# Graph attention with residual and layer norm: part of the turned mask added by GpSimd instead of TensorE, and the next graph's stack transfers issued in its first chunk

### What does this kernel compute?

```python
feats = einsum('bnf,hfo->bhno', x, kernel)
f_self = einsum('bnf,hfd->hbnd', x, attention_kernel)
f_other = einsum('bnf,hfd->hbdn', x, attention_kernel_2)
scores = einsum('hbnd,hbdm->hbnm', f_self, f_other)
masked = adj * scores
masked = where(masked >= 0, masked, 0.2 * masked) / sqrt(16)
masked = masked + where(adj == 0, -1e9, 0)
attn = softmax(masked, axis=-1) * where(adj == 0, 0, 1)
node = relu(einsum('bhnm,bhmo->bhno', attn, feats) + bias)     # (b, n, h*o)
out = layernorm(x + node)
```

### What does the change do?

In steps 0, 2, 4, 6, 8, 12, 14, 20 and 22 of every chunk TensorE leaves out the mask's products; GpSimd adds the turned mask to `exps` in SBUF after the leaky rule, and exp waits for that. The mask's entries are 0 or -1e30, so masked entries vanish under exp either way. GpSimd's mask making moves to steps 1, 3, 5, 7 and its split of the third part from step 22 to 11. The projections of the next graph's queries and keys move from slots 15 and 24 of the first chunk to slots 3 and 13, and SyncE issues the stack transfers in the first chunk of the graph instead of the second: two heads ahead of the shift rows' transfer and two behind. The set `VE_STEPS` is empty, so `leaky` on VectorE is never called, and `leaky_of` always gives ScalarE's semaphore.

```diff
--- before.py
+++ after.py
@@ -29,7 +29,9 @@
     LAG = 3
     ADJS = 4
 
-    POOL_STEPS = ()
+    POOL_STEPS = (0, 2, 4, 6, 8, 12, 14, 20, 22)
+
+    VE_STEPS = ()
     SLOTS = 3 * TILES
 
     ctx = ExitStack()
@@ -118,7 +120,8 @@
         shift_step = sem("shift_step")
         shift_ready = sem("shift_ready")
         scores_full = sem("scores_full")
-        leaky_done = sem("leaky_done")
+        leaky_by_act = sem("leaky_by_act")
+        leaky_by_ve = sem("leaky_by_ve")
         probs_ready = sem("probs_ready")
         attended_done = sem("attended_done")
         attended_free = sem("attended_free")
@@ -143,7 +146,7 @@
 
 
 
-        X_T_AT, Q_K_AT, VALUES_AT, FINISH_AT, SHIFTS_AT, SUMS_AT = 15, (15, 24), 15, 10, 28, 8
+        X_T_AT, Q_K_AT, VALUES_AT, FINISH_AT, SHIFTS_AT, SUMS_AT = 15, (3, 13), 15, 10, 28, 8
 
         HOLD = 3
 
@@ -151,8 +154,8 @@
             c, g = i % CPG, i // CPG
             uses = []
             if i == 0:
-                uses += [(3, "x_t", 1)]
-            if c == 0 and g + 1 < GRAPHS:
+                uses += [(3, "x_t", 1), (7, "q_k", (1, 0)), (Q_K_AT[1], "q_k", (1, 1))]
+            elif c == 0 and g + 1 < GRAPHS:
                 uses += [(Q_K_AT[0], "q_k", (g + 1, 0)), (Q_K_AT[1], "q_k", (g + 1, 1))]
             if c == 1 and g + 1 < GRAPHS:
                 uses += [(VALUES_AT, "values", g + 1)]
@@ -216,6 +219,11 @@
         def pool_adds(k, u):
 
             return len(POOL_STEPS) * k + sum(at <= u for at in POOL_STEPS)
+
+        def leaky_of(g):
+
+            by_ve = len(VE_STEPS) * (g // STEPS) + sum(at <= g % STEPS for at in VE_STEPS)
+            return (leaky_by_ve, by_ve) if g % STEPS in VE_STEPS else (leaky_by_act, g + 1 - by_ve)
 
         def load_stacks(eng, g, heads):
             parts = (part1, part2, part3)
@@ -294,30 +302,32 @@
 
             for k in range(CHUNKS):
                 c, g = k % CPG, k // CPG
-                stacks = c == 1 and g + 1 < GRAPHS
-                if stacks:
-                    sp.wait_ge(part3_ready, g + 3)
-                    load_stacks(sp, g + 1, (0,))
+                stacks = c == 0 and g + 1 < GRAPHS
                 if k + 1 < CHUNKS:
                     if k > 0:
 
                         sp.wait_ge(scores_full, STEPS * k)
+                        sp.wait_ge(mask_added, pool_adds(k - 1, STEPS))
                     for t in range(CT):
                         turn_mask(k + 1, t)
                 for t in range(CT):
-                    if stacks and t + 1 < HEADS:
-                        load_stacks(sp, g + 1, (t + 1,))
                     if k + 3 < CHUNKS:
                         sp.wait_ge(mask_ready, CT * (k + 2) + t + 1)
                         load_adj(k + 3, t)
                 load_residual(k)
+                if stacks:
+
+                    sp.wait_ge(part3_ready, g + 3)
+                    load_stacks(sp, g + 1, (0, 1))
+                if k + 1 < CHUNKS:
+                    load_shifts(k + 1)
+                if stacks:
+                    load_stacks(sp, g + 1, (2, 3))
+                if k > 0:
+                    store_chunk(k - 1)
                 if c == 0 and 2 <= g + 2 < GRAPHS:
                     sp.wait_ge(wide_full, use_no["x_t", g + 1])
                     load_x(g + 2)
-                if k + 1 < CHUNKS:
-                    load_shifts(k + 1)
-                if k > 0:
-                    store_chunk(k - 1)
             store_chunk(CHUNKS - 1)
             sp.wait_ge(out_landed, 16 * chunk_loads(CHUNKS - 1))
 
@@ -339,7 +349,7 @@
                              pattern=[[3, HEADS]], channel_multiplier=-1).then_inc(consts_gp, 1)
             gp.wait_ge(consts_gp, 8)
 
-            MASK_AT, RESIDUAL_AT, NORM_AT, SHIFT_AT, SPLIT_AT = (1, 3, 7, 9), 13, 23, 17, 22
+            MASK_AT, RESIDUAL_AT, NORM_AT, SHIFT_AT, SPLIT_AT = (1, 3, 5, 7), 13, 23, 17, 11
 
             def make_mask(k, t):
                 n = CT * k + t
@@ -355,7 +365,7 @@
             def add_mask(k, u):
                 g, mt, n = STEPS * k + u, u // 2, width(k)
                 m = slice(0, rows_of(mt))
-                gp.wait_ge(leaky_done, g + 1)
+                gp.wait_ge(*leaky_of(g))
                 gp.tensor_tensor(exps[m, g % EXPS, :, 0:n], exps[m, g % EXPS, :, 0:n],
                                  mask_t[m, k % 2, mt, 0:n].rearrange("m (a n) -> m a n", a=1).to_broadcast(
                                      [rows_of(mt), 2, n]), ALU.add).then_inc(mask_added, 1)
@@ -468,7 +478,8 @@
             def exp_pair(k, mt):
                 at, m = (STEPS * k + 2 * mt) % EXPS, slice(0, rows_of(mt))
                 both = exps[m, at:at + 2, :, 0:width(k)].rearrange("m g h n -> m (g h) n")
-                act.wait_ge(leaky_done, STEPS * k + 2 * mt + 2)
+                for u in (2 * mt, 2 * mt + 1):
+                    act.wait_ge(*leaky_of(STEPS * k + u))
                 if 2 * mt in POOL_STEPS or 2 * mt + 1 in POOL_STEPS:
                     act.wait_ge(mask_added, pool_adds(k, 2 * mt + 1))
                 act.activation(both, both, ACT.Exp, scale=SCALE).then_inc(probs_ready, 1)
@@ -486,14 +497,14 @@
 
             for k in range(CHUNKS):
                 for u in range(STEPS):
-                    g = STEPS * k + u
-                    act.wait_ge(scores_full, g + 1)
-                    if u % 2 == 0 and g >= EXPS:
-
-                        act.wait_ge(attended_done, g // 2 - EXPS // 2 + 1)
-                    m = slice(0, rows_of(u // 2))
-                    act.activation(exps[m, g % EXPS, :, 0:width(k)], scores[m, g % 2, :, 0:width(k)],
-                                   ACT.Prelu, alpha=SLOPE).then_inc(leaky_done, 1)
+                    g, m = STEPS * k + u, slice(0, rows_of(u // 2))
+                    if u not in VE_STEPS:
+                        act.wait_ge(scores_full, g + 1)
+                        if g >= EXPS:
+
+                            act.wait_ge(attended_done, g // 2 - EXPS // 2 + 1)
+                        act.activation(exps[m, g % EXPS, :, 0:width(k)], scores[m, g % 2, :, 0:width(k)],
+                                       ACT.Prelu, alpha=SLOPE).then_inc(leaky_by_act, 1)
                     if u % 2 == 1:
                         for slot, kind, arg in uses[k]:
                             if slot // 3 == u // 2 and kind in ("x_t", "q_k", "values"):
@@ -600,6 +611,16 @@
                     last = ve.bn_aggr(moments[:, t, :], stats[:, t, :])
                 last.then_inc(stats_ready, 1)
 
+            def leaky(k, u):
+                g, m = STEPS * k + u, slice(0, rows_of(u // 2))
+                ve.wait_ge(scores_full, g + 1)
+                if g >= EXPS:
+
+                    ve.wait_ge(attended_done, g // 2 - EXPS // 2 + 1)
+                raw = scores[m, g % 2, :, 0:width(k)]
+                ve.scalar_tensor_tensor(exps[m, g % EXPS, :, 0:width(k)], raw, SLOPE, raw,
+                                        ALU.mult, ALU.max).then_inc(leaky_by_ve, 1)
+
             for a in range(2):
                 rest_of(0, a)
             for a in range(2):
@@ -616,6 +637,8 @@
             REST_AFTER, STATISTICS_AT = 2, 29
             for k in range(CHUNKS):
                 for slot in range(SLOTS):
+                    if slot % 3 < 2 and slot // 3 * 2 + slot % 3 in VE_STEPS:
+                        leaky(k, slot // 3 * 2 + slot % 3)
                     if slot == SUMS_AT and k > 0:
                         empty_attended(k - 1)
                     for s, kind, arg in uses[k]:
@@ -743,7 +766,7 @@
                 for u in range(STEPS):
                     g, mt, pair = STEPS * k + u, u // 2, u % 2
                     if g >= 2:
-                        pe.wait_ge(leaky_done, g - 1)
+                        pe.wait_ge(*leaky_of(g - 2))
                     rows, m0, n0, n = rows_of(mt), mt * TILE, c * CHUNK, width(k)
                     for j in range(2):
                         h = 2 * pair + j
```

### Where does the old version spend its time?

How to read it: one execution, slowest core, us unless ns; L and a number is a source line. 1 busy time by engine, 2 the same in 40 slices (tenths; PEclk the granted TensorE clock), 3 DMA queues, 4 the chain that set the end, 5 groups by cost and what they waited for, 6 DMA issues and landing times.

```text
span 1254.8 us, 17294 instructions
## 1 busy us (share of the span) xinstructions
PE 1138.2 (91%) x6178; PEld 400.1 (32%) x6256; DVE 806.7 (64%) x1883; ACT 1075.9 (86%) x907; POOL 353.9 (28%) x482
## 2 busy tenths in 40 slices
PE   2768999989999999989999899999999899999984
PEld 1122333323333233323333233333333233333321
DVE  6846766766866666857667668667668566777500
ACT  1047899999999899998999899998999989999995
POOL 3041331331322413324313413224133233131221
PEclk9999999999999999999999999999999999999997
DMA  5780654516806267324746168052664146333000
GB/s 146 202 241 18 123 134 124 155 25 130 232 21 165 43 143 199 66 106 89 172 124 156 25 130 234 18 165 54 170 160 94 65 94 175 116 61 56 7 13 4
DMA packets 216741, 139.83 MB, mean 111 GB/s; under 512 B 197360, under 2 KB 198512, under 8 KB 216656
## 3 DMA queue, kind: packets, MB, share of 16 engines
q1 hardware_dynamic: 214112, 137.44, 43.7%
q10 hardware_dynamic: 2544, 1.29, 0.5%
HBM read 78.28 MB, written 3.07 MB: 65 GB/s over the span
## 4 chain that ended last, share of the span: by engine, by line
PE 74%; DVE 15%; ACT 6%; issue 3%; POOL 1%; SPq 1%; DMA 0%; DVEq 0%; ACTq 0%; POOLq 0%
PE turn L697 20%; PE attended L722 17%; PE scores L754 17%; PE scores L752 15%; DVE masked_out L537 8%; ACT exps L495 3%; ACT exps L474 2%; DVE masked_out L524 2%; DVE rest L573 1%; DVE masked_out L546 1%; PE turn L657 1%; PE turn L691 1%; ACT part L460 1%; PE turn L665 1%; PE turn L686 1%
## 5 line engine op out<-in xcount | busy, mean ns | idle before, releaser
L495 ACT ACTIVATE exps<-scores 128x1024 f32<-128x1024 f32 (+3 forms) x576 | 567.8, 1009 | 142.7 <-PE scores L754 137.7
L537 DVE CUSTOM_DVE_ANT_0 masked_out<-turn,mask 128x1024 bf16<-128x1024 f32 (+1 forms) x368 | 449.8, 1222 | 238.6 <-PE turn L697 230.6
L474 ACT ACTIVATE exps<-exps 128x2048 f32<-128x2048 f32 (+3 forms) x288 | 539.8, 1875 | 0.0
L754 PE MATMUL scores<-q_stack,k_stack 108*128 108x512 bf16 (+3 forms) x1152 | 432.4, 375 | 9.4 <-DMA q_stack<-shift_rows 4.1
L752 PE MATMUL scores<-mask_t,eye_b 128*128 128x512 bf16 (+3 forms) x1074 | 403.6, 376 | 7.7 <-ACT exps L495 7.7
L697 PE MATMUL turn<-k_stack,q_stack 96*128 96x512 bf16 (+1 forms) x1128 | 361.5, 385 | 44.8 <-DVE halves L537 16.2
L722 PE MATMUL attended<-exps,values 128*32 128x512 f32 (+3 forms) x2304 | 303.6, 599 | 3.0 <-ACT exps L474 3.0
L546 DVE CUSTOM_DVE_ANT_0 masked_out<-turn,mask 128x476 bf16<-128x476 f32 (+1 forms) x368 | 238.8, 649 | 46.2 <-PE turn L697 43.2
L697 PEld LDWEIGHTS turn<-k_stack,q_stack 96*128 96x128 bf16 (+1 forms) x1128 | 97.2, 100 | 338.6 <-DVE halves L537 120.0
L752 PEld LDWEIGHTS scores<-mask_t,eye_b 128*128 128x128 bf16 (+1 forms) x1152 | 115.6, 100 | 186.5 <-ACT exps L495 42.2
L754 PEld LDWEIGHTS scores<-q_stack,k_stack 108*128 108x128 bf16 (+1 forms) x1152 | 115.6, 100 | 116.6 <-issue 0.8
(11 more groups left out here) (58 smaller groups left out, 370.5 us busy)
## 6 DMA issues: line engine op xcount, KB each, us to landing
adj_in<-in_adj_dram SPq DMA_DIRECT2D x88, 750.0 KB, 5.7
q_stack<-part SPq DMA_DIRECT2D x180, 46.9 KB, 2.3
k_stack<-part SPq DMA_DIRECT2D x180, 46.9 KB, 2.2
adj_in<-in_adj_dram SPq DMA_DIRECT2D x8, 468.8 KB
x_in<-in_x_dram SPq DMA_DIRECT2D x8, 352.0 KB
residual<-in_x_dram SPq DMA_DIRECT2D x16, 128.0 KB
out_dram<-normed SPq DMA_DIRECT2D x16, 128.0 KB
mask_t<-mask SPq DMA_TRANSPOSE x96, 4.2
```

The costliest lines, as they stand in the source:

```text
L474: act.activation(both, both, ACT.Exp, scale=SCALE).then_inc(probs_ready, 1)
L495: act.activation(exps[m, g % EXPS, :, 0:width(k)], scores[m, g % 2, :, 0:width(k)], ACT.Prelu, alpha=SLOPE).then_inc(leaky_done, 1)
L537: ve.tensor_tensor_reduce(out=masked_out[n, 0, 0:2 * CHUNK], in0=wide[n, :, :].rearrange("n b m -> n (b m)"), in1=mask[n, k % 2, t, 0:2 * ...
L754: last = pe.matmul(into, k_stack[:, p, h, m0:m0 + rows], q_stack[:, p, h, n0:n0 + n], start=u in POOL_STEPS, stop=True, skip_group_check=True)
```

### What were the times without the change?

| what | value |
|---|---|
| time, median of 3 runs | 1255.73 us (1254.9 to 1258.28) |
| profiled execution: its own time, its span | 1256.75 us, 1254.8 us |
| granted TensorE clock, mean | 0.991 |
| TensorE busy | 1138.2 us, 91% |
| ScalarE busy | 1075.9 us, 86% |
| VectorE busy | 806.7 us, 64% |
| GpSimd busy | 353.9 us, 28% |
| DMA queue of SyncE, share of 16 engines | 43.7% |

### What was predicted before the run?

TensorE and ScalarE were taken as nearly level, with ScalarE setting the pace once about 93 us of its waits were gone. The sum was 1256 - 65 + 12 = 1203 us, range 1175 to 1240.

### Faster or slower?

Change in run time: -1.7%.

The changed kernel took 1235.88 us (median of 4 runs, 1232.1 to 1236.13), the kernel before 1255.78 us; the ratio is 0.9831 with a 95% interval of 0.9808 to 0.9855. That is 19.9 us faster, where 53 us were forecast; the time lies inside the range of 1175 to 1240 us, the gain is well under half of the forecast. A change of less than 2% counts as "same", to which the prediction gave a chance of 0.04. The profiled execution took 1235.71 us with a span of 1234.0 us.

What follows compares the result with a forecast made beforehand.

Steps and rivals of the forecast that it cites:

- the removed products: Mask's products left out in 9 of 24 steps, 432 in all: TensorE loses about 94 us of work, 65 us recovered.
- the queue's term: GpSimd's additions and 24 transfers ahead of the shift rows, which may delay seven chunks' start: together 12 us added.
- The cap: ScalarE's waits for scores, 137.7 us, without the 44.9 us start: a quicker TensorE gives back at most about 93 us.
- GpSimd's additions: 216 additions, about 2.2 us each; in steps 0 to 8 five and four masks fill about 17 of 18 us.
- The strongest way to slower: Additions take 4 us rather than 2.2, exp waits 8 us per chunk: about 1383 us; chance of slower 0.13.

### Why was the prediction wrong?

**The main cause.** The change was worth 19.9 us and not 53, above all because the shift rows' transfer, which the next chunk's scores wait for, stood behind 24 stack transfers in SyncE's queue. With that one transfer moved ahead of them the kernel took 1201.0 us instead of 1235.9: 34.9 us had been lost to it. Six times TensorE ran dry for 3.5 to 4.7 us at the start of a graph's second chunk (24.2 us in all), and then it ran at half its clock, a product every 0.43 us instead of 0.22. With TensorE kept busy in the gaps, the shift rows as late as ever, the kernel took 1224.8 us; so 11 of the 34.9 us were the clock.

**The sum, as it came out.** The kernel before took 1255.8 us. The change without its additions gave 1245.3 us (10.5 off), the additions on top, with the shift rows in time, 1201.0 us (44.3 off), and the lateness brought it to 1235.9 us (34.9 on): -10.5 - 44.3 + 34.9 = -19.9 us. The prediction had -65 for the removed products and +12 for everything on GpSimd and in the queue. So the queue's term was 22.9 us too small, the gain 20.7 us too large, and 10.5 us came that nobody had forecast. Without those 10.5 us the time would have been about 1246 us, outside the range of 1175 to 1240 us: that it lies inside is luck.

**The removed products: 65 us forecast, 44 measured.** The mechanism was right: TensorE loses 432 products of 0.217 us, 94 us of work, and ScalarE caps what comes back. The cap was taken too high. The prediction took all waits of ScalarE but the longest, 93 us, as within reach; 18 us of them lay with that longest wait in the first 130 us, in the start-up and the first chunk, and stayed (62.8 us before, 61.8 with the additions and the shift rows in time). Of the 74.8 us behind, 32.6 us remained, 63 waits of up to 1.4 us. ScalarE was then busy 973.5 of the 1010 us from 130 to 1140 us, 96%, against 932.1 before, so not much was left to win. The cap was also not made of waits alone: from the kernel before to the one with the shift rows in time ScalarE's waits for scores fell by 43.3 us and its busy time, overlaps counted once, by 11.3 us (1075.9 to 1064.6), which the prediction treated as fixed.

**GpSimd's additions.** The prediction took them at 2.2 us and feared that steps 0 to 8, filled to 17 of 18 us, would hold exp. They took 2.09 us, and exp waited for them 1.0 us in the whole span. The strongest way to slower, additions of 4 us, did not happen.

**The queue.** The prediction saw that 24 transfers stand ahead of the shift rows and may delay seven chunks, but put this and the additions together at 12 us, without setting one time against the other: this is the step that failed. An issue takes 0.6 us of SyncE's time, so 24 take 15 us or more. They cannot begin before the residual's load, which waits for GpSimd's step 13. In the kernel before that load went out at 543.1 us, 22.6 us before the shift rows were ready, and 15 us would have fitted between. But GpSimd's step 13 now stands behind the additions and the earlier split: in the changed kernel the load went out at 547.3 us and the rows were ready at 554.2 us, only 7.0 us later. They left at 564.1 us, when the products of the chunk had ended at 562.2 us. (Without the additions it was 10.8 us, and the rows were just in time.) The prediction also did not ask what an empty TensorE does to the clock. The delay came in six chunks rather than seven.

**The two parts need each other.** The additions alone, with the transfers in their old place, took 1290.8 us, 35 us slower than before, with two signs in the trace. The stacks, which in the kernel before had 1.6 us to spare at the place read, came late, with a wait of TensorE of 5 to 6 us in most graphs, as their transfers stood behind a store that GpSimd now made ready 9 to 12 us later. And exp waited 4.7 us for an addition at the start of six chunks, as the split still stood at the end of the chunk before. So the moved transfers and the moved split each answer to something that the additions bring; their shares were not measured apart. The change without its additions took 1245.3 us. Without the additions the order of the shift rows was worth nothing (1244.7 us). Why the moved transfers, split and projections win 10.5 us by themselves is not settled: of 12.4 us of waits of TensorE for VectorE's subtraction of the first part 0.6 us is left in the trace, and this wait goes with the projections' slots in all seven kernels, but no run isolated its worth.

### What carries over to other kernels?

Before a stage is made faster, look for the transfers that its length had hidden: read in the trace when each lands and when its reader needs it, and subtract from that slack the time to be saved and the time by which added work delays their start: here the additions on GpSimd moved the start of a row of transfers by more than they shortened the chunk. In a queue that issues in order, a small transfer that the next stage waits for goes ahead of a row of bulk ones; count the row by issue time, here 0.63 us each. And price a gap of TensorE with the slow stretch behind it: here 24 us of gaps cost 35 us.

### What did the runs show of the hardware?

Each gap of 3.5 to 4.7 us was followed by a stretch at a granted clock of 0.5 (summed over 1 us windows, the clock missed 1.7 to 3.4 us of full speed each time, in some of them a part of it before TensorE had work again), and 16 products whose result nobody reads, in gaps of the same length (24.5 us in all against 24.2), prevented it, leaving the time 11 us shorter. The additions by GpSimd, 451 us of them, left the mean of VectorE's costliest operation at 1222 ns, as before, and that of exp at 1897 ns against 1875. A transfer of one 47 KB piece of the stacks took 0.63 us of SyncE's queue from start to start, and the shift rows' transfer took 2.7 us from its issue to the product that waited for it.
